# First layer of a two-layer attention and expert kernel run as one stage by batch element

### Which function is being tuned?

```
x = x + attention0(layernorm(x), ctx)      # 8 heads of 4
x = x + experts0(layernorm(x))             # 8 experts, 2 per token
x = x + attention1(layernorm(x), ctx)      # 16 heads of 16
x = x + experts1(layernorm(x))             # 15 experts, 3 per token, and one shared by all

def experts0(x):                           # T = 2048 tokens, capacity 640 rows per expert
    xn = (xf - mu) / sqrt(var + 1e-05) * gamma + beta      # a layernorm of its own
    probs = softmax(xn @ Wr.T)
    top_p, top_i = top_k(probs, 2)
    # rank of a (token, choice) within its expert, in order; kept if rank < 640
    buf[expert, rank] = xn[token]
    g, u = split(buf @ W12.T)              # 1024 each
    y = (silu(g) * u) @ W3.T
    out[token] += y[expert, rank] * (top_p * kept)
```

### What does the change do?

`setup`, `project`, `attend` and `route0` go; one stage `layer0` takes their place. In it only batch elements 0 and 1 are projected before attention begins; the projections of 2 and 3, the output projection, the norm and the router of finished elements are placed at fixed steps of the attention loop, on the same ring of two PSUM banks as the row maxima. GpSimd takes over most of the norms' roots and applications. The two norms are computed as one: the second one's variance follows from the first's (`twice`). Normed tokens go to memory in token order. A slot list is made by multiplying two one-hot matrices, as the second layer already does; each expert's rows are gathered by that list straight from memory, and its results scattered to the place of their token and choice. `layer1` loads them with plain transfers in place of the gathers. The keys of the second layer are made between the steps of the last element's norm and routing. The core of the diff, without the parts of `layer0` that only restate removed code:

```diff
...
-def norm_seed(dve, link, ln, b):
+def norm_seed(dve, link, ln, b, twice=False):
+
 
     ts = slice(b * TPB, (b + 1) * TPB)
     for t in range(b * TPB, (b + 1) * TPB):
         ins = dve.bn_aggr(ln.mv[:, t, :], ln.stats[:, t, :])
     link(ins)
-    link(dve.tensor_scalar(ln.var[:, ts], ln.mv[:, ts, 1], EPS, None, ALU.add))
+    if twice:
+        link(dve.tensor_scalar(ln.var[:, ts], ln.mv[:, ts, 1], 1 + EPS, EPS * EPS, ALU.mult, ALU.add))
+    else:
+        link(dve.tensor_scalar(ln.var[:, ts], ln.mv[:, ts, 1], EPS, None, ALU.add))
...
+            def scatter(e):
+                for i in range(NTE):
+                    n = e * NTE + i
+                    pool.wait_ge(y_done, n + 1)
+                    pool.indirect_dma_start(
+                        out=env.yk0[:, :], out_offset=bass.IndirectOffsetOnAxis(ap=env.target0[:, n:n + 1], axis=0),
+                        in_=YS[:, i, :], in_offset=None, bounds_check=K0 * TOK - 1, oob_is_err=False).then_inc(y_stored, 16)
+
+            for e in range(E0):
+                if e:
+                    scatter(e - 1)
+                if e + 2 < E0:
+                    pool.wait_ge(tp_ready, NTE * (e + 1))
+                for c in range(PIECES):
+                    if e + 1 < E0:
+                        load_weights_low(pool, ew, e + 1, (e + 1) % 2, [c])
+                    if e + 2 < E0 and c < NTE:
+                        gather0(pool, env, e + 2, c)
+            scatter(E0 - 1)
+            pool.wait_ge(y_stored, 16 * NTE * E0)
...
+TURN_OT0, PROJECT0, TURN_XF0, ROUTE0 = 6, (8, 9), 15, 17
+TURN_XN0, KEYS0, QUERY0, VALUE0 = 0, 2, 3, 5
...
+            sp.wait_ge(stacks_done, 1)
+            store("k", 0)
+            store("q", 0)
+            load(0)
+            load(1)
+            store("k", 1)
+            store("q", 1)
+            load(2)
...
+            for g in range(NG):
+                b, j = divmod(g, 2)
+                if g + 3 < NG:
+                    if g:
+                        sp.wait_ge(at.s2_ready, 4 * TPB * g)
+                    load(g + 3)
+                if g + 1 < NG:
+                    at.shift(sp, g + 1)
+                if j == 0 and b + 2 < BATCH:
+                    store("k", b + 2)
+                    store("q", b + 2)
+                if g == 0:
+                    sp.wait_ge(consts, 3)
+                if g < 4:
+                    sp.dma_start(env.yk0[:, :].rearrange("(n p a) d -> n p (a d)", n=4, p=P)[g], zeros[:, :]).then_inc(filled, 16)
+                if j == 1 and b >= 2:
+                    store_rows(b - 2)
+                if g == 5:
+                    sp.wait_ge(ring.ready, ring.number["q", BATCH - 1] + 1)
+                    sp.dma_start(Wk[:, :, :], ins[f"Wk{after.name}"].rearrange("(k p) c -> p k c", p=P)).then_inc(wk_loaded, 16)
+                    sp.wait_ge(filled, 64)
+                    load_weights(sp, ins, env.EW, 0, 0, range(STAGES))
+            store_rows(BATCH - 2)
+            for c in range(STAGES, PIECES):
+                load_weights(sp, ins, env.EW, 0, 0, [c])
+                split.store(sp, c - STAGES)
+            store_rows(BATCH - 1)
+            for i in range(PIECES - STAGES, n_k):
+                split.store(sp, i)
+            for j in range(PB):
+                sp.wait_ge(split.stored[j], 48 * n_k // PB)
...
+            for b in range(1, BATCH):
+                norm_root_pool(pool, link, pre, b)
+                norm_apply(pool, pre, X, XN[:, b * TPB:(b + 1) * TPB, :], b)
+            pool.memset(zeros[:, :], 0.0).then_inc(consts, 1)
...
+            for b in range(BATCH - 1):
+                norm_root_pool(pool, link, post, b)
+                if b >= 2:
+                    pool.wait_ge(ring.ready, ring.number["xf", b - 2] + 1)
+                norm_apply(pool, post, X, XF[:, b % 2, :, :], b)
+                affine(b)
+            load_weights_low(pool, env.EW, 0, 0, range(STAGES))
+            affine(BATCH - 1)
+            load_weights_low(pool, env.EW, 0, 0, range(STAGES, PIECES))
+            for k in range(K0):
+                pool.wait_ge(eq_done, k + 1)
+                pool.tensor_tensor(COLHOT[:, k, :, 1, :], EQ[:, k % 2, :, :],
+                                   env.tile_no[:, k, :].unsqueeze(2).to_broadcast([P, NT, N0]), ALU.mult).then_inc(hi_done, 1)
+            for b in range(2):
+                pool.wait_ge(env.rows_stored[b], 16 * BATCH // 2)
+            pool.wait_ge(decoded, 1)
+            for e in range(2):
+                for i in range(CAP0 // P):
+                    gather0(pool, env, e, i)
+
+        @block.tensor
...
+            def numbers(k):
+                pe.wait_ge(rowhot_done, k + 1)
+                pe.wait_ge(lo_done, k + 1)
+                pe.wait_ge(hi_done, k + 1)
+                for t in range(NT):
+                    m = pe.matmul(ids, ROWHOT[:, k, t, :], COLHOT[:, k, t, :, :].rearrange("p a i -> p (a i)"),
+                                  start=(k == 0 and t == 0), stop=(k == K0 - 1 and t == NT - 1))
+                if k == K0 - 1:
+                    m.then_inc(ids_ready, 1)
...
+            for g in range(NG):
+                b, j = divmod(g, 2)
+                for kt in range(TPB):
+                    for s in range(2):
+                        i = 2 * kt + s
+                        S, o = UNITS * g + i, UNITS * j + i
+                        at.scores(pe, g, kt, 2 * s)
+                        at.scores(pe, g, kt, 2 * s + 1)
+                        if g + 2 < NG:
+                            at.maxima(pe, g + 2, i)
+                        if kt == 0 and g:
+                            at.values(pe, g - 1, TPB - 1, s)
+                        if i == 3:
+                            if j == 0:
+                                pe.wait_ge(va_done, 2 * (b + 1))
+                            at.values(pe, g, 0, 0)
+                        if kt and i != 2:
+                            at.values(pe, g, kt - 1, s)
+                        if i == 1 and g + 1 < NG:
+                            at.turn(pe, g + 1)
+                        if i == 4 and g:
+                            at.turn_out(pe, g - 1)
+                        if b + 2 < BATCH and o == TURN_XN0:
+                            turn_xn(b + 2)
+                        if b + 2 < BATCH and o == KEYS0:
+                            keys(b + 2)
+                        if b + 2 < BATCH and o == QUERY0:
+                            query(b + 2)
+                        if b + 2 < BATCH and o == VALUE0:
+                            turn_values(b + 2)
+                        if due(S, TURN_OT0) is not None:
+                            pe.wait_ge(small_loaded, 112)
+                            turn_ot(due(S, TURN_OT0))
+                        if due(S, PROJECT0[0]) is not None:
+                            projection(due(S, PROJECT0[0]), 0)
+                        if due(S, PROJECT0[1]) is not None:
+                            projection(due(S, PROJECT0[1]), 1)
+                        if due(S, TURN_XF0) in (0, 1):
+                            turn_xf(due(S, TURN_XF0))
+                        if due(S, ROUTE0) in (0, 1):
+                            router(due(S, ROUTE0))
+            for s in range(2):
+                at.values(pe, NG - 1, TPB - 1, s)
+            at.turn_out(pe, NG - 1)
...
+            turn_xf(BATCH - 2)
+            router(BATCH - 2)
+            pe.wait_ge(wk_loaded, 32)
+            pe.wait_ge(at.exp_done, 4 * TPB * NG)
+            split.product(pe, 0, ctxT)
+            turn_ot(BATCH - 1)
+            split.product(pe, 1, ctxT)
+            for s in range(2):
+                projection(BATCH - 1, s)
+            split.product(pe, 2, ctxT)
+            split.product(pe, 3, ctxT)
+            turn_xf(BATCH - 1)
+            split.product(pe, 4, ctxT)
+            router(BATCH - 1)
+            for i in range(5, n_k):
+                split.product(pe, i, ctxT)
+            pe.wait_ge(run_done, 1)
+            pe.wait_ge(at.osb_done, NG)
+            pe.matmul(rk, env.before[:, :], w.all[:, :, :], start=True, stop=False)
+            pe.matmul(rk, env.ones[:, :], w.run[:, 0:NT, :], start=False, stop=True).then_inc(rk_ready, 1)
+            for k in range(K0):
+                numbers(k)
...
+            at.keep(act, NG - 1)
+            keep_xf(BATCH - 2)
+            act.wait_ge(wk_loaded, 32)
+            load_weights_high(act, env.EW, 0, 0, [0])
+            split.first(act, 0)
+            keep_ot(BATCH - 1)
+            load_weights_high(act, env.EW, 0, 0, [1])
+            split.first(act, 1)
+            load_weights_high(act, env.EW, 0, 0, [2])
+            split.first(act, 2)
+            split.first(act, 3)
+            load_weights_high(act, env.EW, 0, 0, [3])
+            keep_xf(BATCH - 1)
+            split.first(act, 4)
+            split.first(act, 5)
+            act.wait_ge(lg_sub, 1)
+            act.activation(w.ex[:, :, :], w.lg[:, :, :], ACT.Exp).then_inc(ex_done, 1)
+            split.first(act, 6)
```

(141 more changed lines are left out.)

1122 lines of the change are left out of this document (443 added, 679 removed).

### What does the profiler show before the change?

How to read it: one execution, slowest core, us unless ns; L and a number is a source line. 1 busy time by engine, 2 the same in 40 slices (tenths; PEclk the granted TensorE clock), 3 DMA queues, 4 the chain that set the end, 5 groups by cost and what they waited for, 6 DMA issues and landing times. The chain is left out here.

```text
span 1388.3 us, 20538 instructions
## 1 busy us (share of the span) xinstructions
PE 1134.3 (82%) x6724; PEld 762.4 (55%) x6725; DVE 775.0 (56%) x1575; ACT 519.2 (37%) x1083; POOL 451.8 (33%) x463
## 2 busy tenths in 40 slices
PE   5579944623999999999946888898876889999997
PEld 4234423402999999999933334344343555555544
DVE  1689568501664566555446777677716524444426
ACT  1228821301553445434302465556642312223220
POOL 3012113770442234223057133602101326666520
PEclk9869965665999999999986799999997999999999
DMA  3132020374233223321065324242037322222233
GB/s 125 54 113 80 3 61 30 107 201 138 65 130 110 85 65 128 126 72 42 20 168 140 84 64 115 63 123 73 15 127 260 129 84 73 74 77 77 71 112 135
DMA packets 77889, 132.51 MB, mean 95 GB/s; under 512 B 15636, under 2 KB 44141, under 8 KB 76918
## 3 DMA queue, kind: packets, MB, share of 16 engines
q1 hardware_dynamic: 67782, 102.96, 23.6%
q0 software_dynamic: 10032, 28.57, 6.9%
HBM read 92.33 MB, written 41.16 MB: 96 GB/s over the span
## 5 line engine op out<-in xcount | busy, mean ns | idle before, releaser
L1360 DVE TENSOR_REDUCE M<-S 128x2 f32<-128x1024 f32 x128 | 153.2, 1222 | 38.9 <-PE S L1299 36.6
L1345 ACT ACTIVATE PT<-S 128x512 f32<-128x512 f32 x256 | 138.3, 601 | 93.3 <-PE S L1323 92.0
L1010 POOL TENSOR_TENSOR w12l<-stage,w12h 128x1024 fp32r<-128x1024 f32 x32 | 77.3, 2422 | 215.3 <-ACT w12h L1004 215.2
L2056 PE MATMUL bank<-W,XST 128*128 x248 | 123.5, 621 | 6.1 <-issue 4.2
L1186 DVE TENSOR_TENSOR HTm0l<-HFm,HTm0h 128x320 fp32r<-128x320 f32 x128 | 122.0, 953 | 1.0
L1192 DVE TENSOR_TENSOR HFm<-Um,SGm 128x320 f32<-128x320 f32 x128 | 62.3, 487 | 80.5 <-ACT SGm L1155 80.1
L1155 ACT ACTIVATE SGm<-Gm 128x320 f32<-128x320 f32 x128 | 55.9, 437 | 118.8 <-PE Um L1113 118.1
L1126 PE MATMUL Ym<-w3h,HTm0h 128*128 128x256 f32 x320 | 93.3, 292 | 0.0
L1126 PE MATMUL Ym<-w3h,HTm0l 128*128 128x256 f32 x320 | 90.5, 283 | 0.0
L1126 PE MATMUL Ym<-w3l,HTm0h 128*128 128x256 f32 x320 | 90.4, 283 | 0.0
L1970 POOL DMA_INDIRECT yk<-YS,target x62 | 63.0, 1016 | 80.1 <-DVE YS L2291 46.8
(11 more groups left out here) (308 smaller groups left out, 2497.9 us busy)
## 6 DMA issues: line engine op xcount, KB each, us to landing
stage<-in_W12T SPq DMA_DIRECT2D x32, 512.0 KB, 6.0
stage<-in_W3T SPq DMA_DIRECT2D x16, 512.0 KB, 3.9
W<-in_fc1T SPq DMA_DIRECT2D x2, 3840.0 KB, 19.6
scrk<-XF SPq DMA_DIRECT2D x24, 256.0 KB
KS<-scrk SPq DMA_DIRECT2D x32, 192.0 KB
scrq<-parts SPq DMA_DIRECT2D x24, 256.0 KB
QS<-scrq SPq DMA_DIRECT2D x32, 192.0 KB
YG<-yk SPq DMA_DIRECT2D x4, 1536.0 KB, 7.8
```

Of the source, the lines that this page charges most:

```text
L1010: pool.tensor_tensor(ew.part(1, s, c), ew.stage[:, c % STAGES, :], ew.part(0, s, c).bitcast(F32), ALU.subtract).then_inc(ew.low_done, 1)
L1345: act.activation(self.PT[:, kt, 2 * j + h, :], self.S2[:, n % 3, :], ACT.Exp, scale=self.lay.scale).then_inc(self.exp_done, 1)
L1360: dve.tensor_reduce(self.M[:, g % 2, :, h, q], got, AX.X, ALU.max).then_inc(self.ring.dve_free, 1)
L2056: m = pe.matmul(H[:, c % 2, :], XST[:, c % 2, k, :], W1[:, k, bass.ds(e, 1), :], start=(k == 0), stop=(k == KD - 1))
```

### How fast was the old version?

| | |
|---|---|
| median of 3 runs | 1390.79 us |
| profiled execution, its own time | 1389.98 us |
| its span | 1388.3 us |
| PE busy (TensorE matmul) | 1134.3 us, 82% |
| DVE busy (VectorE) | 775.0 us, 56% |
| ACT busy (ScalarE) | 519.2 us, 37% |
| POOL busy (GpSimd) | 451.8 us, 33% |

### What did the forecast say?

Bound by a row of stages each waiting for the one before. First expert transposition near 255 instead of 333.5 us (-78), GpSimd's moves perhaps 3 us more, second layer's norm some 3 us earlier: 1312 us, range 1282 to 1345.

### Faster or slower?

New time over old: 0.9457, so faster.

The changed kernel takes 1313.76 us in the median of four runs (1310.79 to 1315.02); the kernel before took 1389.6 us in runs on the same chip. The ratio is 0.9457, with a 95% interval of 0.9425 to 0.9489: some 76 us less. The span of the profiled execution fell from 1388.3 to 1311.8 us.

A forecast was written before the change was run, and what follows sets the result against it.

The forecast's parts named there:

- The first expert transposition: Start of the first layer's experts: forecast near 255 us instead of 333.5, a gain of 78 us.
- work that the dropped norm pays for: Between last add and slots: dropping the second norm, about 6 us, pays for the second layer's keys.
- Attention starts at 33 us.: First layer: attention starts once two batch elements are projected, at about 33 us instead of 70.5 (-37).
- TensorE is full in attention, so the pieces moved into the loop cost time there.: First layer's attention: TensorE is busy 39.6 of 40 us, so projections, norms and router moved in cost time.
- 64 row maxima at 1.94 us, then one more group of 16 us, so attention ends near 173.: First layer's attention: 64 reductions at the second layer's 1.94 us take 124 us, the last group about 16 more.
- From there 14 us to the last add, 40 to the slots, 10 for the list, 18 to the first transposition.: Attention's end to experts: last element's add, slots as before, slot list, then ten row gathers and stage's end; near 255.
- The experts unchanged, GpSimd's moves perhaps 3 us more.: First layer's experts: unchanged on TensorE; GpSimd's new scatters and gathers may cost 3 us.
- GpSimd's row moves would delay the splitting of the weights by 10 us for each expert: First layer's eight experts: part of the strongest way to slower, ending near 1400 us with broken attention rhythm; slower 0.04.
- The second layer 3 us earlier by the plain loads.: Second layer's norm, ready for its statistics at 723.6 us before, comes some 3 us earlier without the gathers.

### Why was the prediction right, and where its steps were off?

The forecast was 1312 us with a range of 1282 to 1345, and the kernel takes 1313.8. The forecast's main reasons held: an attention that starts early and then takes longer, and a short way from the slots to the experts. That the total is only 2 us off is luck: two errors of some 18 and 16 us stand in it and nearly cancel. The first expert transposition came 18 us later than forecast, and from there to the end the kernel gained 16 us that had not been forecast.

**The main cause.** Four fifths of the gain (60 of 76 us) lie ahead of the first expert product, which moved from 338.3 to 277.9 us. Of these, 24 us lie ahead of the routing's slots: attention starts 37 us earlier and lasts 57 longer, and from its end to the slots it takes 43.5 us less. The other 36.6 us lie between the slots and that product: 70.0 us before, 33.4 after. There the 32 scatters and the re-reading of the rows went, and the second layer's keys had already been stored. Both were needed. With the slot list alone, put into the kernel before, this way still took 59.2 us, and with the keys moved back behind the list, the changed kernel took 58.6: both times the stage waited for the 24 stores of the keys. So the list alone is worth some 11 us of the way, and the earlier keys another 25. In the total the list alone brought about 4 us, since the experts behind it then took 5 us longer, and moving the keys back cost 18. Moving the keys alone was not run; the scatters by themselves were issued for 41 us, more than the whole way now takes. The forecast had named the keys only as work that the dropped norm pays for, and not as what would hold the stage once the scatters were gone.

**Attention starts at 33 us.** Right: 33.4. But interleaving the projections of the last two elements contributed nothing to the total that could be measured. With all four elements projected ahead of the loop, attention started at 50.6 us, the loop was 18.3 us shorter, and the time was the same (1312.8 us). What counts of the earlier start is the move from 70.5 to 50.6 us, which remains with all projections ahead, in one stage instead of set-up, projection and attention in turn. Which part of that stage brought those 20 us was not tried by itself.

**TensorE is full in attention, so the pieces moved into the loop cost time there.** That they cost time was right: the loop grew from 109.6 to 166.4 us. The reason holds for two thirds of it: TensorE is busy 38 us longer, but it also idles 28 us instead of 9, so that the loop is less full than before (83% busy against 92%). With output projection, norm and router of three elements taken out it was 131.6 us, 34.8 us shorter, while the way behind it grew by 45.7 us; the whole lost 10.3 us. So that interleaving is worth about 10 us, not the 45 that it takes off the end.

**64 row maxima at 1.94 us, then one more group of 16 us, so attention ends near 173.** The cadence was right (37.6 to 162.4 us, 124.8 us). The term behind it was mis-sized, and this is the step that failed: 37.4 us followed instead of 16, and attention ended at 199.8 us, 27 us late. Two things were missing in the term. Maxima run two groups ahead of the values, so two groups were left and not one; by themselves these two took 21.6 us in the kernel before, and 22.6 us with the finished elements' work moved behind the loop. And that work of finished elements stands in the last two groups too, which makes the other 15 us. The second layer of the kernel before, from which the cadence was read, has both, and its trace had a nearer number: the values were last copied 30 us behind the end of the last maximum (1001.3 us).

```profile
1031.07 0.58 ACT L1352 COPY OSB<-PV 128x512 f32<-128x512 f32 x1 [1.19 <-PE PV L1333]
```

**From there 14 us to the last add, 40 to the slots, 10 for the list, 18 to the first transposition.** Measured: 13.8, 30.9, 12.5 to the first gather, and 16.1. The stretch of 40 us was 9 shorter than put down. The forecast let the second norm, some 6 us (5.7 in the trace of before), pay for the keys; but with the keys moved out of this stretch it took 28.8 us, so they cost only about 2 there, and most of the norm's time was left over. From the start of the last add to the statistics behind it takes 1.2 us instead of 3.0, too; the last 4 us of the difference were not taken apart. In all, the first transposition came at 273.1 us where 255 was forecast: 18 us late.

**The experts unchanged, GpSimd's moves perhaps 3 us more.** Instead they became 8.7 us shorter (362.5 to 353.8). In the kernel before, SyncE stored an expert's results right ahead of the next weights. With such a store put back, beside the wait in front of it, TensorE idled 12.1 us behind the gate's product and the experts took 368.9 us; with the wait alone, 354.4. With the slot list alone in the kernel before, which keeps that store and no longer loads rows by SyncE, TensorE idled 11.7 us there. So it is the store ahead of the weights that had cost the time, and neither the wait alone nor the row loads; why the kernel before, which had all three, idled only 7.3 us stays open. The forecast had also feared that GpSimd's row moves would delay the splitting of the weights by 10 us for each expert. They cost TensorE nothing: in the whole stretch it shows two waits of 1.4 us together, both ahead of the first product.

**The second layer 3 us earlier by the plain loads.** Hardly: its norm was ready for its statistics 22.5 us behind the last expert result, against 22.8 before. The first row maximum came 3.1 us closer, but at the second layer's expert loop 1.0 us of it was left. Another 6.4 us came in that loop, which the forecast did not have: the wait for the second bias was moved behind the first addition. With it put back the loop took 267.2 us instead of 260.5, as in the kernel before (266.9).

### What carries over to other kernels?

When the work that holds a stage's end is taken away, look in the trace for what ends next: here removing 32 scatters brought the experts' first product only 11 us nearer to the slots until the key stores that ran beside them were moved too, which brought another 25. Interleaving work into a loop whose engines are busy pays only the difference between what it adds there and what it takes off the end, and that can be nothing; the cheapest test is to move the piece ahead of the loop or behind it and compare the whole. A cadence read from one row needs its run-out read from the same place: how long the loop goes on behind the last instruction that was counted, and which other work stands there.

### What did the runs show of the hardware that was not expected?

- A store that no engine waits for slowed TensorE through the transfers behind it. One store of 640 KB issued right ahead of the weight loads moved their landing from 4.3 to 6.0 us in the median, and TensorE's idle time behind the gate's product in the first experts from none to 12.1 us. In the changed kernel the same bytes leave by GpSimd, in five pieces as each tile is done, and nothing waits; whether that is due to the pieces or to the other queue was not separated. The Trainium skill (DMA: Bandwidth & Descriptors, section "Issuing engines are not separate DMA queues") says that transfers of all issuing engines run on the same 16 DMA engines and interleave, so that another issuing engine by itself should not save them from each other. The late loads (6.0 against 4.3 us) agree with sharing, but no run here shows which of the two was the cure.
- The granted clock went down where finished elements' work was mixed into attention. In the stretch behind the last maximum it was 1.00 in the kernel before, where TensorE was busy 19.6 of 21.6 us, and 1.00 again in the changed kernel with that work moved behind the loop. In the changed kernel, where TensorE was busy 31.8 of 37.4 us, it was 0.77 in the mean, a mix of its two levels of 2.4 and 1.2 GHz: the lower one (0.50) from about 171 to 178 and about 190 to 196 us. Ahead of the first of these TensorE had waited 2.5 us for a finished element's norm and then run the router's 16 small products in 2.5 us; ahead of the second it had been busy 1.6 of 3.0 us (186 to 189). Over the whole loop the clock was 0.88 with those steps behind the loop and 0.81 with them in it. How much of the longer loop this makes was not isolated.
